# Last expert, second half: the last three chunks of the down product taken row tile by row tile

## Chip, cores and metric

The kernel runs on one core of one Trainium2 chip. The metric is the device time of one execution in microseconds (us), the median of several runs.

## The reference

The kernel computes a one-layer tower for 8192 tokens: embedding, an attention-like mixing stage, and a feed-forward stage with 8 experts. Only the last stage matters here:

```python
routed = feat[sort_by_expert].reshape(E, C, D)            # E = 8, C = 1024, D = 256
h = layer_norm(routed, ln_g, ln_b)
h = gelu(einsum('ecd,edf->ecf', h, w1) + b1[:, None, :])  # F = 1024
h = einsum('ecf,efd->ecd', h, w2) + b2[:, None, :]        # the down product
out = routed + h
inv = zeros((T,)).at[sort_by_expert].set(arange(T))
return out.reshape(T, D)[inv].reshape(x.shape)            # back to the tokens' order
```

## The kernel before

Each expert has 1024 rows, taken in two halves (`kb`) of 512 rows, and a half has four row tiles of 128 rows (`SUBS = 4`). The hidden width 1024 is cut into eight chunks of 128 (`FC = 8`). `up` makes one chunk for all 512 rows; ScalarE applies gelu and rounds (`hhi`), VectorE takes the remainder (`hlo`), and `down` adds that chunk to the four row tiles' accumulators, one PSUM bank each, by three matmuls a tile (high by high, high by low, low by high). A tile is complete when the last chunk has been added, and `mm2_psum` then counts up by one. VectorE's `finish` adds the residual of that tile, and GpSimd's `scatter` writes its rows to their places in the output by an indirect DMA. The kernel ends when all scatters have landed; the steps behind TensorE are these:

```python
            def finish(e, kb, s):                                  # VectorE
                n = SUBS * (2 * e + kb) + s + 1
                ve.wait_ge(S.mm2_psum, n)
                ve.wait_ge(S.resb_ready, n)
                if e:
                    ve.wait_ge(o_stored[kb][s], 16 * e)
                ve.tensor_tensor(orow[:, kb, s, :], banks[2 + s][:, 0:D], resb[:, kb, s, 0:D], ALU.add
                                 ).then_inc(S.final_done, 1)
...
            def scatter(e, kb, s):                                 # GpSimd
                pl.wait_ge(S.final_done, SUBS * (2 * e + kb) + s + 1)
                pl.sem_inc(S.pool_go, 1)
                to = bass.IndirectOffsetOnAxis(ap=lists[:, e % 3, kb * SUBS + s:kb * SUBS + s + 1], axis=0)
                pl.indirect_dma_start(t["out"], to, orow[:, kb, s, :], None).then_inc(o_stored[kb][s], 16)
```

Of the kernel before, what the change touches and what calls it, by code (L numbers as in the profile page):

```python
# [35 lines left out]
P = 128  # L36
D = 256
KC = D // P
SUBS = 4
# [13 lines left out]
def tower(nc, t):  # L53
# [3 lines left out]
    NM = T // MT  # L57
    V, W = t["table"].shape
    E, _, F = t["w1"].shape
    C = T // E  # L60
    FC = F // P
# [7 lines left out]
    with ctx:  # L69
        def sb(name, shape, dt=F32):  # L70
            return ctx.enter_context(nc.sbuf_tensor(name, shape, dt))

        def sem(name):
            return ctx.enter_context(nc.semaphore(name))

        banks = [ctx.enter_context(nc.psum_tensor(f"bank{i}", [P, 512], F32)) for i in range(8)]
# [138 lines left out]
        hhi = sb("hhi", [P, FC, MT], F32R)  # L215
        hlo = sb("hlo", [P, FC, MT], F32R)
        w2hi = sb("w2hi", [P, FC, D], F32R)
        w2lo = sb("w2lo", [P, FC, D], F32R)
# [12 lines left out]
        S = namedtuple("Sems", names)(*[sem(n) for n in names])  # L231
# [48 lines left out]
        def wait_after(eng, s, v):  # L280

            if not isinstance(v, int) or v > 0:
                eng.wait_ge(s, v)
# [1065 lines left out]
        def _(pe):  # L1349
            mm = pe.matmul  # L1350
# [235 lines left out]
            def up(e, kb, f):  # L1586
# [14 lines left out]
                               start=(w is w1hi and rows is nhi and c == 0), stop=(rows is nlo and c == KC - 1))  # L1601
                x.then_inc(S.mm1_psum, 1)

            def down(e, kb, f):
                k = 2 * e + kb

                pe.wait_ge(S.hlo_ready, FC * k + f + 1)
                if f % 2 == 0:
                    pe.wait_ge(S.w2lo_ready, 4 * e + f // 2 + 1)
                for s in range(SUBS):  # L1610
                    a = slice(s * P, (s + 1) * P)
                    if f == 0:
                        pe.wait_ge(S.b2neg_ready, e + 1)
                        wait_after(pe, S.final_done, SUBS * (k - 1) + s + 1)
                        mm(banks[2 + s][:, 0:D], two_rows[:, :], b2neg[:, e % 2, :], start=True, stop=False)  # L1615
                    for n, (h, w) in enumerate(((hhi, w2hi), (hhi, w2lo), (hlo, w2hi))):
                        x = mm(banks[2 + s][:, 0:D], h[:, f, a], w[:, f, :], start=False,  # L1617
                               stop=(f == FC - 1 and n == 2))
                    if f == FC - 1:
                        x.then_inc(S.mm2_psum, 1)  # L1620
                if f < FC - 1:
                    x.then_inc(S.down_done, 1)

            for x in range(-2, E):
# [4 lines left out]
                each(up, x, 0, 3)  # L1629
                each(count_round, x + 1, 6)  # L1630
                each(down, x, 0, 0)
                each(down, x, 0, 1)
                each(count_round, x + 1, 7)
                each(up, x, 0, 4)
                each(up, x, 0, 5)
                each(count_round, x + 1, 8)
                each(up, x, 0, 6)
                each(down, x, 0, 2)
                each(count_round, x + 1, 9)
                each(up, x, 0, 7)  # L1640
# [94 lines left out]
```

## Time and profile before

| what | before |
|---|---|
| time, median of 3 runs | 874.92 us (873.51 to 875.39) |
| profiled execution: its time, its span | 873.46 us, 871.7 us |
| TensorE matmul (PE) busy | 772.9 us, 89% of the span |
| VectorE (DVE) busy | 701.3 us, 80% |
| ScalarE (ACT) busy | 602.6 us, 69% |
| GpSimd (POOL) busy | 340.4 us, 39% |
| mean granted TensorE clock | 0.96 of full speed |

The profile records one execution, and its span is the time from the first to the last recorded instruction or transfer. Busy shares are averages over the whole span; what bounds a short stretch is read from that stretch. In the timeline each row has its start and its duration in us, the engine, the line of the kernel, the operation with its output and inputs, a count of merged instructions, and in brackets the idle time of the engine before it with what ended it. Matmuls overlap: the start of one to the start of the next is the time that each takes from TensorE, and the recorded duration runs on to its modelled end.

### The profile page before, as it was taken

The page shows a single profiled execution, that of the slowest core. Times are in us where ns is not written, and L with a number is a line of the kernel's source. Part 1 is how long each engine was busy: PE and PEld are TensorE (multiplying, and loading weights), DVE is VectorE, ACT ScalarE, POOL GpSimd, SP SyncE. Part 2 cuts the span into 40 slices and gives each one's busy share as a digit, 9 for nine tenths or more (in the row PEclk, how much of TensorE's full clock was granted, in tenths as well). Part 3 has the DMA queues.
Part 4 walks back from the last instruction along what each step waited for, and adds up shares of the span by engine and source line. Part 5 has one row for each costly group of instructions (what it writes and reads, how often), then busy time and mean ns, then how long its engine had stood idle before and what let it go on. Part 6 is the DMA issues. An engine that isn't in the chain of part 4 may idle for free.

```text
span 871.7 us, 14933 instructions
## 1 busy us (share of the span) xinstructions
PE 772.9 (89%) x4830; PEld 659.7 (76%) x4830; DVE 701.3 (80%) x1542; ACT 602.6 (69%) x1240; POOL 340.4 (39%) x457
## 2 busy tenths in 40 slices
PE   6999999999999999521498989999989999899996
PEld 5878888888888887411397878878878788798996
DVE  4589999999999999968778888798888978548441
ACT  2589889889989998510574856757657577586772
POOL 5234566665555547430303304333043241432521
PEclk9999999999999999865699999999999999999999
DMA  7311122222222211010403204123041040410210
GB/s 193 115 40 34 41 73 59 62 61 60 64 64 58 58 41 50 24 50 1 151 2 124 72 1 159 43 79 113 10 159 43 20 158 25 159 43 26 67 34 28
DMA packets 33806, 58.10 MB, mean 67 GB/s; under 512 B 5614, under 2 KB 25538, under 8 KB 33730
## 3 DMA queue, kind: packets, MB, share of 16 engines
q0 software_dynamic: 9216, 28.06, 11.6%
q1 hardware_dynamic: 23554, 28.47, 9.9%
q8 instruction: 39, 0.64, 0.3%
q10 hardware_dynamic: 960, 0.63, 0.3%
q14 instruction: 37, 0.30, 0.1%
HBM read 40.23 MB, written 16.91 MB: 66 GB/s over the span
## 4 chain that ended last, share of the span: by engine, by line
PE 27%; DVE 15%; issue 6%; DMA 5%; ACT 3%; POOL 2%; POOLq 0%; DVEq 0%; ACTq 0%
PE bank L1600 12%; PE bank L1617 12%; DMA hrow<-h_rows,lists 5%; DVE onehot L1217 4%; PE bank L1433 1%; DVE cnt L1133 1%; ACT nbT L717 1%; DVE hlo L1265 1%; DVE above L1126 1%; POOL hrow L493 1%; DVE w1lo L1235 1%; DVE xhat L1273 1%; DVE lohot L1202 1%; DVE tokhot L1207 1%; PE bank L1615 1%
## 5 line engine op out<-in xcount | busy, mean ns | idle before, releaser
L493 POOL DMA_INDIRECT hrow<-h_rows,lists x64 | 66.4, 1037 | 245.3 <-DVE lists L1228 225.8
L1617 PE MATMUL bank<-w2hi,hhi 128*128 128x256 f32 x512 | 148.5, 290 | 0.0
L1617 PE MATMUL bank<-w2hi,hlo 128*128 128x256 f32 x512 | 144.6, 282 | 0.0
L1617 PE MATMUL bank<-w2lo,hhi 128*128 128x256 f32 x512 | 144.4, 282 | 0.0
L736 ACT ACTIVATE hf<-bank,b1s 128x512 f32<-128x512 f32 x128 | 87.1, 680 | 82.5 <-DVE hlo L1265 42.1
L1265 DVE TENSOR_TENSOR hlo<-hf,hhi 128x512 fp32r<-128x512 f32 x128 | 87.6, 687 | 53.0 <-ACT hhi L743 52.3
L500 POOL DMA_INDIRECT out_rows<-xhat,lists x64 | 66.8, 1044 | 110.0 <-DVE xhat L1273 93.3
L1427 PE MATMUL bank<-proj,eT 128*128 128x265 f32 (+1 forms) x384 | 99.8, 396 | 1.4 <-DVE r L969 1.4
L1617 PEld LDWEIGHTS bank<-w2hi,hhi 128*128 128x128 f32 x512 | 97.7, 191 | 1.8
L1617 PEld LDWEIGHTS bank<-w2lo,hhi 128*128 128x128 f32 x512 | 97.7, 191 | 1.2
L1617 PEld LDWEIGHTS bank<-w2hi,hlo 128*128 128x128 f32 x512 | 97.5, 190 | 0.0
L1600 PE MATMUL bank<-nhi,w1hi 128*128 128x512 f32 x256 | 85.9, 417 | 7.8 <-ACT hf L736 7.8
L1427 PEld LDWEIGHTS bank<-proj,eT 128*128 128x128 f32 (+1 forms) x384 | 71.8, 194 | 14.9 <-issue 2.0
L743 ACT ACTIVATE hhi<-hf 128x512 fp32r<-128x512 f32 x128 | 80.1, 626 | 1.9
L1600 PE MATMUL bank<-nhi,w1lo 128*128 128x512 f32 x256 | 80.9, 397 | 0.0
L1600 PE MATMUL bank<-nlo,w1hi 128*128 128x512 f32 x256 | 80.6, 396 | 0.0
L999 DVE TENSOR_TENSOR_SCAN bm<-resets,bm 128x1024 f32<-128x1024 f32 x32 | 71.4, 2271 | 0.0
L371 POOL DMA_INDIRECT erow<-in_table,row_of x64 | 64.7, 1011 | 13.9 <-issue 13.9
L1492 PE MATMUL bank<-wout,pr 128*128 128x265 f32 x256 | 68.3, 393 | 0.4 <-DVE hrow L1034 0.4
L1457 PE MATMUL bank<-xhi,whi 128*128 128x512 f32 x192 | 67.0, 430 | 0.7 <-ACT xhi L571 0.7
L384 POOL TENSOR_TENSOR sc_e<-var_e,eps 128x2 f32<-128x2 f32 x32 | 13.5, 423 | 128.0 <-ACT xhat L551 128.0
L1466 PE MATMUL bank<-xlo,whi 128*128 128x512 f32 x192 | 63.2, 410 | 0.1
(206 smaller groups left out, 1887.0 us busy)
## 6 DMA issues: line engine op xcount, KB each, us to landing
h_rows<-hrow SPq DMA_DIRECT2D x16, 520.0 KB, 3.2
w1s<-in_w SPq DMA_DIRECT2D x8, 1024.0 KB, 4.9
w2s<-in_w SPq DMA_DIRECT2D x8, 1024.0 KB, 8.8
erow<-in_table,row_of POOLq DMA_INDIRECT x64, 3.6
b2s<-in_b SPq DMA_DIRECT2D x8, 128.0 KB, 3.2
hrow<-h_rows,lists POOLq DMA_INDIRECT x64, 2.8
out_rows<-xhat,lists POOLq DMA_INDIRECT x64, 2.7
work<-in_proj ACTq DMA_DIRECT2D x1, 340.0 KB, 4.4
```

Of the source, the lines that this page charges most:

```text
L371: pl.indirect_dma_start(erow[:, m % 2, s, 0:W], None, t["table"], bass.IndirectOffsetOnAxis(ap=row_of[:, m * SUBS + s:m * SUBS + s + 1], a ...
L493: pl.indirect_dma_start(grow[:, kb, s, :], None, h1_rows, which).then_inc(g_rows[kb][s], 16)
L500: pl.indirect_dma_start(t["out"], to, orow[:, kb, s, :], None).then_inc(o_stored[kb][s], 16)
L736: ac.activation(hf[:, f % 2, :], banks[f % 2][:, :], ACT.Gelu_apprx_tanh, bias=b1s[:, e % 2, f:f + 1]).then_inc(S.gelu_done, 1)
L743: ac.activation(hhi[:, f, :], hf[:, f % 2, :], ACT.Copy).then_inc(S.hhi_ready, 1)
L999: ve.tensor_tensor_scan(mem[:, n, :], resets[:, :], bound[:, n, :], 0.0, ALU.mult, ALU.add).then_inc(S.mem_ready, 1)
L1265: ve.tensor_tensor(hlo[:, f, :], hf[:, f % 2, :], hhi[:, f, :], ALU.subtract).then_inc(S.hlo_ready, 1)
L1427: x = mm(embed_bank(m, s)[:, 0:CE + 1], eT[0:n, s % 2, k * P:(k + 1) * P], proj[0:n, k, :], start=(k == 0), stop=(k == len(WCH) - 1))
L1457: mm(bank[:, :], wts[:, w, k, c * P:(c + 1) * P], xhi[:, k, :], start=(wts is whi and k == 0), stop=False)
L1492: x = mm(mix_bank(m, s)[:, 0:CE + 1], ret[:, m % 2, k, s * P:(s + 1) * P], wout[:, k, :], start=(k == 0), stop=(k == KC - 1))
L1600: x = mm(banks[f % 2][:, :], w[:, b, c, f * P:(f + 1) * P], rows[:, c, :], start=(w is w1hi and rows is nhi and c == 0), stop=(rows is nlo ...
L1617: x = mm(banks[2 + s][:, 0:D], h[:, f, a], w[:, f, :], start=False, stop=(f == FC - 1 and n == 2))
```

## The change

For the second half of the last expert alone, the chunks 5, 6 and 7 are no longer added one after the other to all four row tiles. `down` returns at once for chunks 5 and 6, and for chunk 7 it calls `last_downs`, which goes through the row tiles and adds all three chunks to one before it goes to the next. Each tile's last matmul counts `mm2_psum` up. The matmuls are the same, nine in a row on one bank in place of three.

```diff
+            TAIL = 3
+
+            def last_downs(e):
+
+                k = 2 * e + 1
+                pe.wait_ge(S.w2lo_ready, 4 * (e + 1))
+                for s in range(SUBS):
+                    a = slice(s * P, (s + 1) * P)
+                    for f in range(FC - TAIL, FC):
+                        pe.wait_ge(S.hlo_ready, FC * k + f + 1)
+                        for n, (h, w) in enumerate(((hhi, w2hi), (hhi, w2lo), (hlo, w2hi))):
+                            x = mm(banks[2 + s][:, 0:D], h[:, f, a], w[:, f, :], start=False,
+                                   stop=(f == FC - 1 and n == 2))
+                    x.then_inc(S.mm2_psum, 1)
+
             def down(e, kb, f):
                 k = 2 * e + kb
+                if k == 2 * E - 1 and f >= FC - TAIL:
+                    if f == FC - 1:
+                        last_downs(e)
+                    return
 
                 pe.wait_ge(S.hlo_ready, FC * k + f + 1)
                 if f % 2 == 0:
```

## Rows read from the trace of the kernel before

**Rows 1.** Timeline of the end: last hidden chunk, and matmuls of the down product.

```profile
857.99 0.69 DVE L1265 TENSOR_TENSOR hlo<-hf,hhi 128x512 fp32r<-128x512 f32 x1 [2.13 <-ACT hhi L743]
...
859.27 0.28 PE L1617 MATMUL bank<-w2hi,hhi 128*128 128x256 f32 x1
...
862.39 0.28 PE L1617 MATMUL bank<-w2hi,hlo 128*128 128x256 f32 x1
...
863.47 0.28 PE L1617 MATMUL bank<-w2hi,hlo 128*128 128x256 f32 x1
```

**Rows 2.** The same timeline: VectorE's adds, first and fourth scatter of GpSimd.

```profile
862.71 1.50 DVE L1273 TENSOR_TENSOR xhat<-bank,r 128x256 f32<-128x256 f32 x4 [4.04 <-PE bank L1617]
...
863.95 0.97 POOL L500 DMA_INDIRECT out_rows<-xhat,lists  x1 [14.70 <-DVE xhat L1273]
...
867.77 0.97 POOL L500 DMA_INDIRECT out_rows<-xhat,lists  x1 [0.30 <-issue]
```

**Rows 3.** Timeline of the first half's scatters: one issued beside a subtraction.

```profile
846.61 1.28 POOL L500 DMA_INDIRECT out_rows<-xhat,lists  x1 [0.30 <-issue]
```

## The prediction

> Where the change acts, TensorE bounds the kernel first and GpSimd's scatters after it. The last five chunks of the down product run without a gap, one matmul every 0.12 us, so twelve matmuls of one chunk take 1.44 us and the three that change begin at 859.27 [rows 1]. Row tile 0 gets its last matmul only in the last chunk: it ends at 862.39 + 0.28 = 862.67, the last tile ends at 863.75 [rows 1]. VectorE adds tile 0 from 862.71, GpSimd's first scatter starts at 863.95, 1.28 us after tile 0 left TensorE, and the fourth at 867.77, so they follow each other by 1.27 us while TensorE delivers a tile every 0.36 us [rows 1, 2]. From the fourth scatter to the end of the span (871.7 us) pass 3.93 us.
>
> The change adds and removes no matmul; it moves 18 of the 27 matmuls between 859.27 and the end of tile 0 behind that tile. Tiles then end at about 860.51, 861.59, 862.67 and 863.75. All groups now need the last chunk's hidden values at 859.27; they are written by 857.99 + 0.69 = 858.68, 0.6 us earlier, so TensorE shouldn't stall [rows 1]. With the same 1.28 us the first scatter starts at 861.79; the others follow by 1.27 us, at 863.06, 864.33 and 865.60, each later than its tile plus 1.28 us (862.87, 863.95, 865.03). So 867.77 - 865.60 = 2.17 us come off the end, less a few tenths if a scatter beside VectorE's adds takes 1.28 us in place of 0.97, as one did beside an earlier subtraction [rows 2, 3].
>
> The strongest way to a slower time: scatters issued while TensorE and VectorE still work take twice as long, three times 0.97 us more, which exceeds the gain by 0.75 us: 875.7 us.
>
> The likeliest case is 872.8 us, with a range of 871.8 to 873.9 us. Faster by over 0.2% (below 873.17 us) 0.65, within 0.2% 0.33, slower 0.02; that the gain is so near the bound makes the second case large.

## The result, and the profile after

| what | before | after |
|---|---|---|
| time, median | 874.21 us (4 runs, 873.29 to 875.39) | 870.78 us (4 runs, 869.97 to 872.0) |
| ratio after to before | | 0.9963, 95% interval 0.9945 to 0.9981 |
| profiled execution: its time, its span | 873.46 us, 871.7 us | 871.34 us, 869.6 us |

The kernel is faster, by 3.43 us in the medians (874.21 - 870.78), 0.4%; by the interval, by 1.7 to 4.8 us. The two profiled spans differ by 2.1 us. Of 22 later runs of the kernel before, one took 4292.75 us, with no known cause, and is left out of every number below.

The timeline of the changed kernel's end, the lines that answer to [rows 1] and [rows 2] (start, duration, engine, line, operation; in brackets the idle time before it and what ended it). L1265 is the last hidden chunk's remainder, L1615 a matmul of the new order (the one at 860.02 is the seventh, the first that reads the last chunk), L1273 the add of a tile, L500 a scatter:

```profile
858.02 0.69 DVE L1265 TENSOR_TENSOR hlo<-hf,hhi 128x512 fp32r<-128x512 f32 x1 [2.13 <-ACT hhi L743]
...
859.30 0.28 PE L1615 MATMUL bank<-w2hi,hhi 128*128 128x256 f32 x1
...
860.02 0.28 PE L1615 MATMUL bank<-w2hi,hhi 128*128 128x256 f32 x1
...
860.26 0.28 PE L1615 MATMUL bank<-w2hi,hlo 128*128 128x256 f32 x1
...
860.59 0.42 DVE L1273 TENSOR_TENSOR xhat<-bank,r 128x256 f32<-128x256 f32 x1 [1.88 <-PE bank L1615]
...
861.67 0.42 DVE L1273 TENSOR_TENSOR xhat<-bank,r 128x256 f32<-128x256 f32 x1 [0.66 <-PE bank L1615]
...
861.82 0.97 POOL L500 DMA_INDIRECT out_rows<-xhat,lists  x1 [12.54 <-DVE xhat L1273]
...
863.10 0.97 POOL L500 DMA_INDIRECT out_rows<-xhat,lists  x1 [0.31 <-issue]
...
863.50 0.28 PE L1615 MATMUL bank<-w2hi,hlo 128*128 128x256 f32 x1
863.82 0.42 DVE L1273 TENSOR_TENSOR xhat<-bank,r 128x256 f32<-128x256 f32 x1 [0.65 <-PE bank L1615]
864.37 0.97 POOL L500 DMA_INDIRECT out_rows<-xhat,lists  x1 [0.30 <-DVE xhat L1273]
865.65 0.97 POOL L500 DMA_INDIRECT out_rows<-xhat,lists  x1 [0.30 <-issue]
```

The tail went as forecast, within 0.05 us. TensorE doesn't wait (matmuls from 859.30, the first that needs the last chunk at 860.02, its remainder done at 858.71), tile 0 is complete at 860.26 + 0.28 = 860.54, its add starts at 860.59 in place of 862.71, the first scatter at 861.82 in place of 863.95, the fourth at 865.65 in place of 867.77: 2.12 us. TensorE itself ends no earlier: 863.50 + 0.28 = 863.78 against 863.75 [rows 1]. From the last matmul's end to the fourth scatter's start pass 1.87 us, and before 4.02 us (867.77 - 863.75), so by this distance the tail is worth 2.15 us. From the fourth scatter's start to the end of the span it is 3.95 us in both (869.6 - 865.65, 871.72 - 867.77).

One bracket misleads: the third scatter, at 864.37, is put down to the add that started at 863.82, which is that of the fourth tile. By the code the third scatter needs the third tile's add alone; it starts 1.27 us after the second scatter, as the fourth does after it. The profile names the event that came last, not the one that was needed.

Ahead of the tail the two executions were not alike. VectorE's first remainder of expert 0, before and then after:

```profile
433.78 0.68 DVE L1265 TENSOR_TENSOR hlo<-hf,hhi 128x512 fp32r<-128x512 f32 x1
```

```profile
431.19 0.68 DVE L1265 TENSOR_TENSOR hlo<-hf,hhi 128x512 fp32r<-128x512 f32 x1
```

The changed kernel's execution is 2.6 us ahead there, most of it (1.9 us) gained in the first 25 us, and yet the last remainder comes at 858.02 us, no earlier than before (857.99). The windows show what ate it. Columns: length, busy time of PE, PEld, DVE, ACT and POOL with their instructions, granted TensorE clock, share and rate of the DMA engines. Before, then after:

```profile
430.00:440.00 10.00, 8.86 (x54) 7.26 (x53) 8.00 (x22) 9.62 (x17) 0.00 (x0) 0.96 0.25 78
460.00:470.00 10.00, 6.66 (x61) 5.07 (x60) 9.73 (x23) 4.05 (x8) 2.35 (x3) 1.00 0.04 13
```

```profile
430.00:440.00 10.00, 10.00 (x50) 8.42 (x50) 5.68 (x17) 7.18 (x14) 0.00 (x0) 0.78 0.01 2
460.00:470.00 10.00, 8.22 (x61) 6.31 (x62) 9.72 (x22) 4.28 (x8) 2.57 (x3) 0.83 0.08 18
```

The granted clock, as a share of full speed, was 0.78 in place of 0.96 in one stretch and 0.83 in place of 1.00 in the other. In the first, TensorE, which had been busy for about 9 of the 30 us before 430 us in both executions, stayed at the lower of its two levels (1.2 GHz) for longer; in the second it fell to it again, and in the execution before it did not. Nothing in these stretches was touched by the change. So single executions can differ by a microsecond or two ahead of the change, and the median of four may too. Whether the 1.3 us of the result beyond the tail's 2.15 us are that, or are bound to the program, the two traces can't tell.

### The profile page after: what moved, and what is told of

Its sections match the earlier page's. It is cut to its first block, busy times and chain, and to the rows that moved or that the text cites. A ratio compares the mean times of both kernels' runs of the same rounds, so it can differ in the third digit from the quotient of the medians.

```text
span 869.6 us, 14933 instructions
## 1 busy us (share of the span) xinstructions
PE 774.5 (89%) x4830; PEld 661.1 (76%) x4830; DVE 701.5 (81%) x1542; ACT 602.7 (69%) x1240; POOL 340.9 (39%) x457
## 4 chain that ended last, share of the span: by engine, by line
PE 27%; DVE 15%; issue 6%; DMA 5%; ACT 3%; POOL 2%; POOLq 0%; DVEq 0%; ACTq 0%
PE bank L1600 13%; PE bank L1636 11%; DMA hrow<-h_rows,lists 5%; DVE onehot L1217 4%; PE bank L1433 1%; DVE cnt L1133 1%; ACT nbT L717 1%; POOL hrow L493 1%; DVE hlo L1265 1%; DVE w1lo L1235 1%; DVE above L1126 1%; DVE xhat L1273 1%; DVE lohot L1202 1%; DVE tokhot L1207 1%; PE bank L1634 1%
## 5 line engine op out<-in xcount | busy, mean ns | idle before, releaser
L1636 PE MATMUL bank<-w2hi,hhi 128*128 128x256 f32 x500 | 145.1, 290 | 0.0
L1636 PE MATMUL bank<-w2hi,hlo 128*128 128x256 f32 x500 | 141.2, 282 | 0.0
L1636 PE MATMUL bank<-w2lo,hhi 128*128 128x256 f32 x500 | 141.0, 282 | 0.0
L1265 DVE TENSOR_TENSOR hlo<-hf,hhi 128x512 fp32r<-128x512 f32 x128 | 87.5, 687 | 53.2 <-ACT hhi L743 52.6
L500 POOL DMA_INDIRECT out_rows<-xhat,lists x64 | 66.8, 1044 | 108.1 <-DVE xhat L1273 91.6
L1636 PEld LDWEIGHTS bank<-w2hi,hhi 128*128 128x128 f32 x500 | 95.4, 191 | 1.8
L1636 PEld LDWEIGHTS bank<-w2lo,hhi 128*128 128x128 f32 x500 | 95.4, 191 | 1.2
L1636 PEld LDWEIGHTS bank<-w2hi,hlo 128*128 128x128 f32 x500 | 95.2, 190 | 0.0
```

What stands on the lines that cost most here:

```text
L1265: ve.tensor_tensor(hlo[:, f, :], hf[:, f % 2, :], hhi[:, f, :], ALU.subtract).then_inc(S.hlo_ready, 1)
```

## The experiments

**The changed kernel again, unaltered** (no edit):

> The changed kernel once more, unaltered. In its first trace the fourth scatter started 865.65 - 863.78 = 1.87 us after the last matmul's end, against 867.77 - 863.75 = 4.02 us before: 2.15 us of tail, while the medians differ by 874.21 - 870.78 = 3.43 us. Theory: the change is worth the tail alone, 2.1 us, ratio 0.9976, and the other 1.3 us was chance of eight executions (start-up loads and the granted clock). Rival: something outside the tail became systematically shorter by 1.3 us, ratio 0.9961 again. In the trace both expect 1.9 us from the last matmul's end to the fourth scatter's start.

Measured: median 871.57 us of 11 runs (870.14 to 872.77) beside 874.28 us of 21 runs of the kernel before (872.23 to 875.80); ratio 0.997, interval 0.996 to 0.9981. That is 2.7 us in the medians (874.28 - 871.57), 1.7 to 3.5 us by the interval. The tail's 2.1 us lie within it, the first result's 3.4 us only just. In the trace the fourth scatter starts at 866.49, 1.86 us after the last matmul's end (864.35 + 0.28 = 864.63). By itself this doesn't separate the two theories.

**The new order, with the first scatter held to the third tile's add:**

```diff
             def scatter(e, kb, s):
-                pl.wait_ge(S.final_done, SUBS * (2 * e + kb) + s + 1)
+                hold = 2 if (e == E - 1 and kb == 1 and s == 0) else 0
+                pl.wait_ge(S.final_done, SUBS * (2 * e + kb) + s + 1 + hold)
```

> The changed order of matmuls is kept, and the first scatter of the last half waits for the third tile's add in place of the first's. Theory: the gain is the earlier release of the first scatter and nothing else; the first scatter then starts about 1.28 us after the third tile's last matmul ends, the fourth 4.0 us after TensorE's end as in the kernel before, and the time is that of the kernel before, ratio 1.000. Rival one: part of the gain lies outside the tail, ratio 0.9985. Rival two: the spread of the tiles and adds helps in itself, ratio 0.9976.

Measured: median 873.77 us of 12 runs (871.72 to 875.47); ratio 0.9996, interval 0.9984 to 1.0007. Its timeline, the four adds and the first and fourth scatter:

```profile
860.46 0.42 DVE L1274 TENSOR_TENSOR xhat<-bank,r 128x256 f32<-128x256 f32 x1 [1.88 <-PE bank L1616]
861.54 0.42 DVE L1274 TENSOR_TENSOR xhat<-bank,r 128x256 f32<-128x256 f32 x1 [0.66 <-PE bank L1616]
862.62 0.42 DVE L1274 TENSOR_TENSOR xhat<-bank,r 128x256 f32<-128x256 f32 x1 [0.65 <-PE bank L1616]
863.69 0.42 DVE L1274 TENSOR_TENSOR xhat<-bank,r 128x256 f32<-128x256 f32 x1 [0.65 <-PE bank L1616]
863.85 0.97 POOL L501 DMA_INDIRECT out_rows<-xhat,lists  x1 [14.70 <-DVE xhat L1274]
...
867.67 0.97 POOL L501 DMA_INDIRECT out_rows<-xhat,lists  x1 [0.30 <-issue]
```

The adds come as early and as far apart as in the changed kernel, the first scatter 1.23 us after the third add starts, and the fourth at 867.67, 4.01 us after TensorE's end (863.38 + 0.28 = 863.66), within a hundredth the distance of before. The gain in the tail is gone. So the earlier tiles and adds don't shorten the tail in themselves, and by the times the gain isn't theirs either (0.9976 lies outside the interval); what paid is the earlier release of the first scatter. A gain outside the tail of 1.3 us (0.9985) stands at the edge of the interval and isn't excluded by it. Run beside each other, the changed kernel and the held one differ by 873.77 - 871.57 = 2.20 us.

**Four chunks row tile by row tile, in place of three:**

```diff
-            TAIL = 3
+            TAIL = 4
```

> The last four chunks row tile by row tile, in place of three. Tile 0 then ends 1.08 us earlier than with three, and tiles follow by 1.44 us, more than the 1.27 us of a scatter. Theory: GpSimd's chain no longer bounds; the fourth scatter starts 1.28 us after the last matmul's end (1.87 us with three chunks), so 0.6 us more are gained. Rival: the end follows the first tile, the fourth scatter starts 0.8 us after the last matmul's end. Both: TensorE doesn't wait for the last chunk, since nine matmuls of 0.12 us stand before the first that needs it, 858.9 against 858.68 us.

Measured, one run: 870.31 us, span 868.6 us. Its timeline, the first and fourth add, the scatters and the last matmul:

```profile
859.07 0.42 DVE L1273 TENSOR_TENSOR xhat<-bank,r 128x256 f32<-128x256 f32 x1 [0.80 <-PE bank L1615]
860.30 0.97 POOL L500 DMA_INDIRECT out_rows<-xhat,lists  x1 [11.46 <-DVE xhat L1273]
...
861.74 0.97 POOL L500 DMA_INDIRECT out_rows<-xhat,lists  x1 [0.47 <-issue]
...
863.06 0.28 PE L1615 MATMUL bank<-w2hi,hlo 128*128 128x256 f32 x1
...
863.18 0.97 POOL L500 DMA_INDIRECT out_rows<-xhat,lists  x1 [0.47 <-issue]
863.38 0.42 DVE L1273 TENSOR_TENSOR xhat<-bank,r 128x256 f32<-128x256 f32 x1 [1.01 <-PE bank L1615]
864.62 0.97 POOL L500 DMA_INDIRECT out_rows<-xhat,lists  x1 [0.47 <-issue]
```

The scatters now follow by 1.44 us, TensorE's pace, and the fourth starts 1.28 us after TensorE's end (864.62 - 863.34), as the theory had it; the rival's 0.8 us is out. The chain of four scatters bounds the tail with three chunks, TensorE with four. The 0.47 us of idle time ahead of each scatter, put down to "issue", are in truth the wait for the tile's add: each scatter starts 1.23 to 1.24 us after its add starts. One run of the whole kernel is no measure of 0.6 us; the distance in the trace is.

**Second and third traces of three programs**, to see whether the time ahead of the tail is bound to the program:

The kernel before:

> The kernel before once more, for a second trace. Open is whether the time beyond the tail is bound to the program or changes from execution to execution. In the two traces of the changed kernel VectorE ended the start-up early (its write of the last piece of the output weights stands at 22.6 us in the first) and took the first remainder of expert 0 at 431.2 and 431.9 us; in the trace of before at 24.5 and 433.8 us. Chance: this second trace lies anywhere between 431 and 434 us at the first remainder. Rival, bound to the program: it lies at 433.8 us again, within 0.3 us.

The changed kernel:

> The changed kernel a third time. Chance: the first remainder of expert 0 is taken anywhere between 431 and 434 us. Rival, bound to the program: between 431.2 and 431.9 us again. Both: the fourth scatter starts 1.9 us after the last matmul's end.

The held kernel:

> The changed order with the first scatter held to the third tile's add, a second trace. Chance: the first remainder of expert 0 anywhere between 431 and 434 us. Rival, bound to the program: at 433.7 us again, within 0.3 us. Both: the fourth scatter starts 4.0 us after the last matmul's end.

Measured, one run each: 874.11, 870.86 and 875.12 us (one more run of the kernel before beside them: 872.78 us). The first remainder of expert 0 in the second trace of before, the third of the changed kernel and the second of the held one:

```profile
431.73 0.68 DVE L1265 TENSOR_TENSOR hlo<-hf,hhi 128x512 fp32r<-128x512 f32 x1
```

```profile
432.78 0.68 DVE L1265 TENSOR_TENSOR hlo<-hf,hhi 128x512 fp32r<-128x512 f32 x1
```

```profile
432.29 0.68 DVE L1266 TENSOR_TENSOR hlo<-hf,hhi 128x512 fp32r<-128x512 f32 x1
```

None of the three lies where the rival put it (433.8, 431.2 to 431.9, 433.7). The same kernel before gave 433.78 and 431.73 us, so the start-up isn't bound to the program. Nor is the granted clock: in the second trace of the kernel before the two stretches read as they did with the change, 0.77 and 0.83 in place of 0.96 and 1.00:

```profile
430.00:440.00 10.00, 10.00 (x50) 8.38 (x50) 5.80 (x19) 7.65 (x14) 0.00 (x0) 0.77 0.04 10
460.00:470.00 10.00, 8.06 (x68) 6.05 (x65) 9.72 (x23) 3.83 (x7) 2.13 (x3) 0.83 0.05 13
```

The scatters in the second trace of before and the third of the changed kernel, first and fourth:

```profile
864.57 0.97 POOL L500 DMA_INDIRECT out_rows<-xhat,lists  x1 [14.70 <-DVE xhat L1273]
...
868.39 0.97 POOL L500 DMA_INDIRECT out_rows<-xhat,lists  x1 [0.30 <-issue]
```

```profile
861.35 0.97 POOL L500 DMA_INDIRECT out_rows<-xhat,lists  x1 [12.54 <-DVE xhat L1273]
...
865.17 0.97 POOL L500 DMA_INDIRECT out_rows<-xhat,lists  x1 [0.30 <-issue]
```

All traces side by side (the end of the last matmul is its start and duration in the timeline):

| kernel | last matmul ends, us | fourth scatter starts | distance |
|---|---|---|---|
| before, two traces | 863.75, 864.37 | 867.77, 868.39 | 4.02, 4.02 |
| changed, three traces | 863.78, 864.63, 863.31 | 865.65, 866.49, 865.17 | 1.87, 1.86, 1.86 |
| held, two traces | 863.66, 865.41 | 867.67, 869.43 | 4.01, 4.02 |
| four chunks | 863.34 | 864.62 | 1.28 |

The distance behind TensorE is the program's, within 0.01 us; the time up to TensorE's end wanders by 2.1 us over all traces, 0.6 to 1.75 us for one and the same kernel. It goes with the granted clock from 430 to 440 us. In four of the eight traces that was 0.96 to 1.00, and the last matmul ended at 863.31 to 863.75 us; in the other four it was 0.72 to 0.78, and the last matmul ended at 863.78 to 865.41 us. The kernel before, the changed one and the held one each have traces in both groups.

## Why the prediction was right about the tail and wrong about the time

**Main cause of the measured outcome.** The kernel got faster because the first of the last four scatters is released 2.1 us earlier: with the last three chunks taken row tile by row tile, tile 0 needs 9 of the 36 matmuls of those chunks and not 27 of them to be complete. With the new order kept, but the first scatter held back to the third tile's add, the kernel took 873.77 us beside 871.57 us for the change and 874.28 us for the kernel before: 2.20 of the 2.71 us hang on that release, and the other 0.5 us, between the kernel before and the new order with that scatter held back, lie within the noise (ratio 0.9996, interval 0.9984 to 1.0007).

**The tail: right.** The forecast said that TensorE runs through to the same end, that tile 0's scatter starts 1.28 us after its last matmul, that the other three follow by 1.27 us each, and that 2.17 us come off. In the trace TensorE's end moved by 0.03 us (863.75 to 863.78), the first scatter started 1.28 us after tile 0 (860.54 to 861.82), the steps were 1.27 to 1.28 us, and the fourth scatter came 2.12 us earlier (867.77 to 865.65). In three traces of the change it starts 1.86 to 1.87 us after TensorE's end, in two of the kernel before 4.02 us: 2.15 us.

**No stall for the last hidden chunk: right, with more room than forecast.** The forecast let all regrouped matmuls need the last chunk from the first on, 0.6 us after it is written (858.71 against 859.30 us in the trace of the change). But six matmuls of the two chunks before it come first, and the first that reads it starts at 860.02, 1.3 us after it is written.

**The slower scatter beside VectorE: it didn't come.** The forecast took off a few tenths in case that a scatter beside an add takes 1.28 us in place of 0.97. All four took 0.97 us, the first of them while an add ran (861.67 to 862.09). The trace of the kernel before had shown as much: there, too, the first of the last four scatters, at 863.95, ran beside adds that ended at 864.21, and took 0.97 us. Beside a subtraction scatters did take longer, as in the first half of the same expert with the change:

```profile
846.39 0.69 DVE L1265 TENSOR_TENSOR hlo<-hf,hhi 128x512 fp32r<-128x512 f32 x1 [1.81 <-ACT hhi L743]
...
846.64 1.29 POOL L500 DMA_INDIRECT out_rows<-xhat,lists  x1 [0.30 <-issue]
...
847.75 0.69 DVE L1265 TENSOR_TENSOR hlo<-hf,hhi 128x512 fp32r<-128x512 f32 x1 [0.67 <-ACT hhi L743]
...
848.23 1.05 POOL L500 DMA_INDIRECT out_rows<-xhat,lists  x1 [0.30 <-issue]
```

With 0.44 us beside the subtraction (846.64 to 847.08) the scatter took 1.29 us, with 0.21 us 1.05 us. The add reads one operand from PSUM, the subtraction both from SBUF; that this is the reason is argued from these cases and was not tried. The Trainium skill, "SBUF — State Buffer", section "SBUF: two separate sides", says that VectorE with two SBUF inputs and a GpSimd operation that reads SBUF (a scatter's list of rows lies there) lock each other out of a shared pair of ports; by that rule the subtraction stretches a scatter and the add does not, and the trace agrees (1.29 and 0.97 us). The scatter grew by less than its time beside the subtraction, by 0.32 us in 0.44 us. The slower side, scatters of double length for 875.7 us, didn't come either: the first two scatters ran while TensorE still worked, and took 0.97 us.

**The time itself: wrong, by the size of one term.** 872.8 us was forecast (874.92 us, the median of three runs of the kernel before, less 2.17 us), with a range of 871.8 to 873.9; 870.78 us was measured, 2.0 us lower. The step that failed is the first term, the time for all that lies ahead of the tail: one median of three runs stood for it, and the range allowed about 1 us to either side. Two things came together. First, with a fourth run the median of the kernel before was 874.21 us, and 21 further runs gave 874.28 us: 0.6 to 0.7 us of the miss. Second, the measured gain, 3.43 us, was 1.3 us above the forecast one. Eleven further runs of the change had a median of 871.57 us, 0.8 us above the first four, still 0.2 us below the range; against the 21 runs the gain was 2.7 us (ratio 0.997, interval 0.996 to 0.9981, or 1.7 to 3.5 us). Beside the kernel with the first scatter held back it was 2.20 us.

The traces show why one median of a few runs is a weak base. Executions of one and the same kernel reach TensorE's end up to 1.75 us apart (863.31 to 864.63 us for the change, 863.75 and 864.37 for the kernel before, 863.66 and 865.41 with the first scatter held back). The start-up varies (in the kernel before VectorE took the first remainder, `hlo`, of expert 0 at 433.78 us in one trace and at 431.73 in another), and so does the time for which TensorE stays at its lower clock around 430 us (granted 0.96 of full speed in the one and 0.77 in the other, in the same ten microseconds). The recorded times go the same way: of the 21 runs of the kernel before, the six with a mean granted clock of 0.960 to 0.962 took 872.23 to 873.65 us, the eleven with 0.950 to 0.953 took 874.03 to 875.80 us. Of the first four runs of the change two had 0.962 and 0.963 (870.22 and 869.97 us) and two 0.956 (871.34 and 872.00 us); of the eleven further ones only two had more than 0.958. So the first four were in part a lucky draw.

**What stays open.** The tail's 2.15 us are shown. That the other 1.3 us of the first result are chance fits all traces, where the last matmul ended at 863.31, 863.78 and 864.63 us with the change and at 863.75 and 864.37 us before; and the rival that the start-up is bound to the program fell, as both kernels were early there in one trace and late in another (433.78 and 431.73 us before, 431.19 to 432.78 us with the change). With the further runs 0.6 us beyond the tail are left (2.71 - 2.15). The intervals are wide: up to 1.4 us outside the tail (3.5 - 2.15) aren't excluded by the times alone. What decides for how long an execution stays at the lower clock was not tried.

**What still bounds the tail.** With three chunks it is GpSimd's chain of four scatters. With four chunks row tile by row tile the fourth scatter started 1.28 us after TensorE's end in place of 1.87 us, and the scatters took TensorE's pace, 1.44 us: a further 0.6 us by the trace, with one run of 870.31 us.

## What to carry to other kernels

Where results of one engine pass through a slower chain behind it (here 1.27 us a scatter against 0.36 us a tile), order the last work so that the first result is complete early, and compute the end as the later of "first result plus the whole chain" and "last result plus one link"; both can be read from the trace of the kernel before, and here they held to 0.05 us. Test such a reading by putting back the release alone. And give the total a range from the spread of executions, not from the tail: the time ahead of the tail differed by up to 2.1 us between traces, so the distance from a fixed event of the tail (the last matmul) is the better measure for an effect of 0.2%.

## What the runs showed of the hardware

- From the start of an add on VectorE to the start of the scatter that waits for it pass 1.23 to 1.24 us whatever the order (862.71 to 863.95 before; 860.59 to 861.82 with the change; 863.38 to 864.62 with four chunks): 0.42 us of add and 0.81 to 0.82 us between its end and GpSimd's start. In a row the scatters keep 1.27 us, with 0.30 us between them.
- A scatter of 128 rows of 1 KB lands 2.4 us after its issue (the median of the last four, before and after; 2.7 us over all 64). The Trainium skill, "DMA: Bandwidth & Descriptors", section "Anatomy of one DMA — SWDGE (gpsimd) path", gives about 2.0 us fixed plus the bytes at 436 GB/s; an estimate from it is 2.3 us for 131,072 bytes, and the trace agrees.
- After a stretch with little to do (busy about 9 of the 30 us before 430 us, at a granted clock of 0.50 of full speed), TensorE's granted clock stayed low for a different time from execution to execution of one and the same program: 0.96 from 430 to 440 us in one trace of the kernel before, 0.77 in the other. Over eight traces the higher readings (0.96 to 1.00) go with a last matmul that ends at 863.31 to 863.75 us, the lower ones (0.72 to 0.78) with 863.78 to 865.41 us, whatever the edit.
